# Step-size projection on three column parts of TensorE, with the turn as the sum, and TensorE's blocks written out

## The edit

The weights of the step sizes get 32 columns for each of the three channel tiles, 12 filled and 20 zero. The three products no longer add up in one place: each writes its own 32 partitions of the bank. ScalarE copies 96 partitions with a bias that is zero outside the first 12. The four transposes become four matmuls against a constant of 96 rows and 12 columns whose ones add the three parts. The weights and the biases are cleared once at the start. On TensorE the loop over blocks 1 to 5 is replaced by seven blocks written out behind block 0.

```diff
+K_SUM = K_M96 + 1
+NK = K_SUM + NH
@@
+    for h in range(NH):
+        k[h:CT * PART:PART, K_SUM + h] = 1
@@
-        w_dt = sb("w_dt", [P, CT, NH])
+        w_dt = sb("w_dt", [P, CT, PART])
@@ dt_pe
             for k in range(CT):
-                mm = nc.tensor.matmul(ps[0:NH, it.bank("d"), :], w_dt[:, k, :], xs_[:, k, bass.ds((it.i + 1) * TB, TB)],
-                                      start=(k == 0), stop=(k == CT - 1))
+                mm = nc.tensor.matmul(ps[PART * k:PART * (k + 1), it.bank("d"), :], w_dt[:, k, :],
+                                      xs_[:, k, bass.ds((it.i + 1) * TB, TB)], start=True, stop=True)
@@ turn_dt_pe
             for c in range(NC):
-                mm = nc.tensor.transpose(ps[:, YB, EX + c * NH:EX + (c + 1) * NH], dt_row[0:NH, c * CH:(c + 1) * CH],
-                                         ident[0:NH, 0:NH])
+                mm = nc.tensor.matmul(ps[:, YB, EX + c * NH:EX + (c + 1) * NH],
+                                      dt_row[0:CT * PART, c * CH:(c + 1) * CH], kf[0:CT * PART, K_SUM:K_SUM + NH],
+                                      start=True, stop=True)
@@ TensorE's program
                 block_pe(pe, b, 0)
-                with pe.Fori(1, NB - 2) as i:
+                for i in range(1, NB):
                     block_pe(pe, b, i)
-                block_pe(pe, b, NB - 2)
-                block_pe(pe, b, NB - 1)
@@ take_row
-            nc.scalar.activation(dt_row[0:NH, :], ps[0:NH, it.bank("d"), :], ACT.Identity,
-                                 bias=beta[0:NH, XT_ + NT:XT_ + NT + 1]).then_inc(s["row_ready"], 1)
+            rows = slice(0, CT * PART)
+            nc.scalar.activation(dt_row[rows, :], ps[rows, it.bank("d"), :], ACT.Identity,
+                                 bias=beta[rows, XT_ + NT:XT_ + NT + 1]).then_inc(s["row_ready"], 1)
@@ VectorE, once at the start
+            step(V.memset(w_dt[:], 0.0))
+            step(V.memset(beta[:], 0.0))
@@ VectorE, once a sample
-                    ins = V.tensor_scalar(w_dt[:, k, :], w_dt_raw[:, k, :], gn_ab[:, k, 0:1], None, ALU.mult)
+                    ins = V.tensor_scalar(w_dt[:, k, 0:NH], w_dt_raw[:, k, :], gn_ab[:, k, 0:1], None, ALU.mult)
```

More of the change, by code:

```diff
@@ L66 @@
 K_M96 = K_EPS + 1
-NK = K_M96 + 1
+K_SUM = K_M96 + 1
+NK = K_SUM + NH
 B_ID, B_BIG, B_SEL = 0, 128, 256
@@ L800, in beta_pe @@
                             if m == XT_ + NT:
-                                rows, w = NH, w_dt[:, k, :]
+                                rows, w = NH, w_dt[:, k, 0:NH]
                             else:
```

## The program it belongs to

```python
useq = u.reshape(B, C, L).transpose(0, 2, 1)          # C = 384 channels, L = 4096 pixels
zxbcdt = useq @ in_proj_w.T
z = zxbcdt[..., :D_INNER]                             # 768
xBC = zxbcdt[..., D_INNER:D_INNER + CONV_DIM]         # 768 + 64 + 64, then a 3x3 convolution and silu
dt = jax.nn.softplus(zxbcdt[..., D_INNER + CONV_DIM:] + dt_bias)   # 12 heads: the step size
...
dA = dtc * A                                          # A = -exp(A_log)
dA_cs = jnp.cumsum(dA, axis=2)
Lmat = jnp.exp(dA_cs[:, :, :, None, :] - dA_cs[:, :, None, :, :])
att = jnp.einsum('bcihn,bcjhn->bcijh', Ch, Bh) * Lmat * dtc[:, :, None, :, :]
...
y = (y - mu) / jnp.sqrt(var + EPS) * norm_w + norm_b
out = (y * z) @ out_proj_w.T
```

## The kernel as it stood

| | |
|---|---|
| median of 3 runs | 5375.62 us (5369.95 to 5380.03) |
| the profiled execution's own time | 5375.66 us |
| its span in the profile | 5373.9 us |
| mean granted TensorE clock | 0.941 |
| TensorE matmul busy | 4811.9 us, 90%, 20834 instructions |
| VectorE busy | 3426.5 us, 64% |
| ScalarE busy | 2689.7 us, 50% |
| GpSimd (POOL) busy | 1796.8 us, 33% |
| chain that ended last, by engine | PE 65%, DVE 13%, issue 13%, ACT 5%, POOL 2% |

### Profiler output for the unedited kernel

One profiled execution on the slowest core, in us unless ns is written; L12 is line 12 of the kernel. 1 busy time (PEld: TensorE's weight loads), 2 busy tenths in 40 slices (PEclk: granted clock), 3 DMA queues, 4 the chain that ended last, 5 costly groups with the idle time before them and its releaser, 6 DMA issues.

```text
span 5373.9 us, 76236 instructions
## 1 busy us (share of the span) xinstructions
PE 4811.9 (90%) x20834; PEld 2332.6 (43%) x20834; DVE 3426.5 (64%) x5932; ACT 2689.7 (50%) x4718; POOL 1796.8 (33%) x2200
## 2 busy tenths in 40 slices
PE   5999799998799879999879987999987998799997
PEld 3333444444433344444443334444444333444443
DVE  4553688784455378878445537888844553787884
ACT  2444466663344456566334445656523443565652
POOL 2000355454200135555320013555532001355553
PEclk9999799999799979999979997999997999899998
DMA  2000000000100000000000000000000000000000
GB/s 88 0 0 0 3 17 14 28 14 26 36 0 0 0 3 17 14 27 14 28 34 0 0 0 5 14 18 24 15 29 32 0 0 0 5 14 22 20 20 32
DMA packets 35583, 82.80 MB, mean 15 GB/s; under 512 B 4640, under 2 KB 4864, under 8 KB 34304
## 3 DMA queue, kind: packets, MB, share of 16 engines
q1 hardware_dynamic: 35328, 79.91, 4.4%
HBM read 46.34 MB, written 25.17 MB: 13 GB/s over the span
## 4 chain that ended last, share of the span: by engine, by line
PE 65%; DVE 13%; issue 13%; ACT 5%; POOL 2%; DMA 1%; DVEq 0%; ACTq 0%; SPq 0%; POOLq 0%
PE ps L460 16%; PE ps L623 10%; PE ps L610 8%; PE ps L433 5%; PE ps L545 4%; PE ps L444 4%; PE ps L407 3%; DVE ps L1559 2%; PE ps L710 2%; PE ps L705 2%; DVE arena L1689 2%; PE ps L675 1%; DVE arena L1643 1%; ACT arena L1156 1%; PE ps L723 1%
## 5 line engine op out<-in xcount | busy, mean ns | idle before, releaser
L460 PE MATMUL ps<-arena 128*97 128x512 f32 x2048 | 1057.9, 600 | 45.4 <-ACT arena L1143 45.4
L1143 ACT ACTIVATE arena<-ps 128x512 f32<-128x512 f32 x1024 | 604.3, 596 | 832.0 <-PE ps L444 829.8
L1559 DVE SCALAR_TENSOR_TENSOR ps<-arena,vec,ps 128x512 f32<-128x512 f32 x1344 | 915.1, 749 | 53.1 <-ACT ps L1049 47.6
L1490 DVE TENSOR_REDUCE maxes<-ps 128x1 f32<-128x512 f32 x896 | 592.1, 687 | 440.7 <-PE ps L407 436.8
L871 ACT ACTIVATE arena<-ps 128x384 f32<-128x384 f32 x768 | 373.0, 486 | 702.6 <-PE ps L676 492.8
L1408 POOL TENSOR_TENSOR x_sample<-x_sample,arena 128x512 f32 x96 | 121.6, 1267 | 1657.2 <-ACT arena L1134 1657.2
L545 PE MATMUL ps<-x_sample,w_in 128*128 (+2 forms) x1344 | 627.0, 605 | 4.9 <-ACT arena L1035 1.9
L1296 POOL TENSOR_TENSOR arena<-arena 128x384 f32<-128x384 f32 x256 | 292.0, 1141 | 792.0 <-ACT arena L871 792.0
L623 PE MATMUL ps<-arena,w_out 128*128 128x512 f32 x1152 | 526.7, 608 | 20.9 <-DVE arena L1899 20.9
L610 PE MATMUL ps<-x_sample,w_in 128*128 (+1 forms) x1152 | 523.2, 598 | 0.0
L460 PEld LDWEIGHTS ps<-arena 128*97 128x97 f32 x2048 | 326.3, 165 | 368.2 <-ACT arena L1143 167.0
(11 more groups left out here) (202 smaller groups left out, 7320.1 us busy)
## 6 DMA issues: line engine op xcount, KB each, us to landing
out<-x_sample SPq DMA_DIRECT2D x96, 256.0 KB, 2.0
x_sample<-x SPq DMA_DIRECT2D x96, 256.0 KB, 3.1
w_in<-win SPq DMA_DIRECT2D x4, 2496.0 KB, 11.9
arena<-arena SPq DMA_DIRECT2D x64, 128.0 KB, 2.4
x_sample<-x SPq DMA_DIRECT2D x3, 2048.0 KB, 12.4
arena<-wproj SPq DMA_DIRECT2D x4, 576.0 KB, 4.4
w_out<-wout SPq DMA_DIRECT2D x1, 1152.0 KB, 18.5
kf<-consts SPq DMA_DIRECT2D x1, 619.0 KB, 16.8
```

Source lines behind the costliest of these rows:

```text
L460: mm = nc.tensor.matmul(ps[0:97, bass.ds(out_bank(qb), 1), :].rearrange("p a n -> p (a n)"), v_t[:, st - 1, :], p_sb[:, (st - 1) % 4, :], ...
L1143: nc.scalar.activation(p_sb[:, st % 4, :], ps[:, st % 2, :], ACT.Exp, scale=QK ** -0.5).then_inc(s["exps"], 1)
L1490: V.tensor_reduce(maxes[:, n // NB, n % NB:n % NB + 1], ps[:, 2 + n % 2, :], AX.X, ALU.max)\
L1559: ins = V.scalar_tensor_tensor(shaped(acc[:, t, :], ROWS, W) if last else bank, pre[:, t, dy:dy + ROWS, dx:dx + W], vec[:, V_CW + 9 * t + ...
```

## A guess before measuring

TensorE was taken as almost always busy, with a stretch per block set by VectorE. Projection 0.92 us less, turn 0.64 more: net 0.28 in 32 blocks, 9 us, partly lost, plus a few us for the loop: 5368 us, range 5342 to 5388.

## Measured

Run time stayed within half a per cent, down by 0.34%.

| | before | after |
|---|---|---|
| median | 5371.88 us, 7 runs | 5353.78 us, 7 runs |
| ratio | | 0.9966, 95% interval 0.9955 to 0.9977 |
| span of the profiled execution | 5373.9 us | 5352.0 us |
| TensorE matmul busy | 4811.9 us, 20834 instructions | 4779.7 us, 20962 instructions |
| a steady block, turn of the parts to turn of the parts | 90.95 us | 90.17 us |

The kernel became 0.34% faster, 18 us. A steady block is a step between two turns of the parts from block 2 to block 6 of a sample, four steps in each.

The account below looks back on a forecast made before the run.

Parts of the forecast that it names:

- The size of the projection's saving: TensorE's step-size projection: three column parts take four lengths, 1.83 us where six passes took 2.75, saving 0.92 us.
- all three at once: Larger-gain case for the projection: two lengths, 0.92 us, net 1.19 us a block, 38 us, about 5338 us.
- The turn: On TensorE four one-pass transposes (0.41 us) become eight passes with 128-column weight loads (1.05 us): 0.64 us more.
- That VectorE sets the stretch around the projection: Part of the saving only lengthens TensorE's wait before the turned parts, already ending 24 times on VectorE, 18.0 us.
- Writing out the blocks: Writing out TensorE's loop brings a few us; the chain shows no gap where the loop turns.

## Review

### Why the time fell by 18 us, and where the prediction was off

**Main cause.** The step-size projection on three 32-column parts takes 0.99 us of TensorE where it took 2.68, because its three products run at the same time: their first passes start at 786.978, 786.985 and 786.991 us, their second ones together at 787.43 to 787.45. With the products put back into one part and all else as changed, the kernel took 5396.79 us (ratio to before 1.0044) instead of 5353.78 (0.9966), and a steady block 91.53 us instead of 90.17. So the parts alone are worth about 42 us by the ratios. The kernel gained less, because the longer turn (the step that brings the 12 rows to pixels by heads and now also sums the parts) takes back 0.56 to 0.59 us a block (with the four transposes of before, which leave out two thirds of the sum, the kernel took 5332.33 us, ratio 0.9922, and a block 89.58 us). The balance of a steady block: 90.95 - 1.69 (projection) + 0.56 (turn) + 0.35 (a new wait, below) = 90.17.

**The forecast as a whole.** It expected 5368 us, from 5342 to 5388, and most likely no change beyond 0.2%; the kernel came to 5353.78 us, 0.34% faster. The time lies in that range, but not by the sum that led to it: the sum had 0.92 us less projection and 0.64 us more turn, 0.28 us in each of 32 blocks, part of it lost. Measured were 1.69 less, 0.56 more and 0.35 lost in a wait that the sum didn't have, 0.78 us. Part of the error in the projection (0.77 us a block too little saved) was offset by the wait that was left out, and that is luck.

**The size of the projection's saving: wrong, 0.92 us forecast, 1.69 measured.** The forecast read from the state products (four passes of 192 columns on two halves in 0.55 us) that only the second pass of one product overlaps the first of the next, and gave the three parts four lengths. Its step was to scale a pass by its columns: 192/512 of 0.46 us is 0.17, and three of those make 0.52. But the trace of the kernel before has the four starts, 886.586, 886.593, 886.799 and 886.806 us: two pairs, 0.21 us apart. Long passes of the projection started 0.43 us apart for 512 columns; so these short ones cost more per column, and a total fitted the wrong order as well as the right one. The forecast gave all three at once, a projection of 0.92 us, as the way in which the gain would be larger; that is what happened (0.99). The 38 us that it put to this didn't come: it left out the new wait and counted 32 full blocks. The Trainium skill ("TensorE: Matmul & The Clock Gate", "Measured speedup vs the span model") gives 2.38 times for three column tiles with 512 columns. This case shows 2.68/0.99 = 2.7 times, in float32 with two passes a product, and goes by that.

**The turn: right.** Forecast 0.64 us more from the variance sums, eight passes with 128-column weight loads in 1.05 us; the listed time went from 0.41 to 1.06, from start to next start from 0.35 to 0.91, and the block pays 0.59.

**That VectorE sets the stretch around the projection, so that part of the saving is lost in TensorE's wait for VectorE's last split, before it turns the three bf16 parts: wrong.** That wait went from 18.0 us to 19.5 in all, and to 19.9 when the turn was made cheaper still; in a steady block it was 0.42 us before and 0.41 after, and only the first of each sample grew, from 2.6 us to 3.0 or more. The reading came from the chain of waits of the kernel before, which goes around the projection (and leaves TensorE only behind the six products of an input projection, here at 789.90, not at ScalarE's piece before them, as the forecast read it):

```profile
787.04 2.86 PE ps L545 x6
789.92 0.70 ACT arena L1035
790.64 0.64 ACT arena L937
791.44 1.34 POOL arena L1268
792.78 4.29 issue
...
797.16 1.73 issue
...
799.89 0.51 POOL arena L1306
800.40 5.24 issue
...
805.90 0.57 issue
```

Here the chain had followed GpSimd's order back, and "issue" of 4 and 5 us says that it knew no releaser: GpSimd was idle there, and the chain doesn't say what it waited for. TensorE in the same stretch has no wait listed from 792.50 to 812.3 us. Of a block of 90.98 us it was busy for 86.68, and the 4.3 us of idle time lay in a few waits that moved along with it: when TensorE came earlier, what released it came earlier too. In the profile after, the chain goes over the projection (877.21) and the turn (885.37), and TensorE's share of the chain rose from 65% to 71% while "issue" fell from 13% to 8%. But that share doesn't tell either: with the four transposes of before, and with one order changed on GpSimd (below), it was 62% and 64%, with 12% "issue", though both kernels were faster. What tells is TensorE's idle time: 4.3 us of a steady block before, with the blocks written out alone, with the products back in one part and with the order changed on GpSimd, and 4.6 us in the two kernels with the new wait. So the block followed what TensorE had to do, not what the chain with long "issue" pieces went over.

**Something was lost, elsewhere.** Of the 1.69 us, 0.35 went at the y products of unit 1 (the second of a block's eight units), where TensorE got a wait whose releaser the profile doesn't show. They need the decayed C, a product that GpSimd makes. Before, GpSimd had it done at 890.90 us and TensorE came to them at 891.37; now TensorE came earlier and waited, because GpSimd first did another product, the weighted x, for 1.47 us, which it starts only behind VectorE's scaled x. With those two exchanged on GpSimd alone the wait was gone, the block took 89.82 us and the kernel 5342.15 (0.9942).

**Writing out the blocks: right, a few us.** Alone it gave 0.9989 (0.9980 to 0.9998), 5.5 us by the medians; the steady block changed by 0.03 us. The rest went with a slightly higher granted clock (0.941 to 0.944 against 0.938 to 0.942), and whether writing out causes that is open.

**What isn't explained to the microsecond.** In the profiled execution after, the step from block 5 to block 6 took 91.5 us in three samples and 93.1 in the fourth, and not 90.17; the granted clock of that stretch fell to 0.98 and 0.96, a few us of it at the lower of the two levels, 1.2 GHz instead of 2.4. Before, it did so in two samples of four, with the products back in one part in all four, and in the profiles with the turn of before and with the decayed C first in none. The two steps in the profile after (window, its us, busy us of the engines, granted clock before the last two columns):

```profile
924.57:1014.74 90.17, 85.58 (x455) 43.83 (x455) 75.30 (x136) 55.62 (x99) 48.49 (x59) 1.00 0.07 21
1014.74:1106.22 91.48, 87.14 (x455) 45.07 (x455) 75.88 (x136) 55.36 (x99) 48.24 (x59) 0.98 0.07 21
```

Such dips cost 1.3 us each in most of these places. And only the four steps from block 2 to block 6 of a sample are steady: the step from 6 to 7 lost 0.4 to 0.6 us, and the two first ones took 71.2 to 73.5 and 77.6 to 78.7 us before, 71.3 to 71.4 and 77.7 after, at a granted clock of 0.78 to 0.91, so that the gain can't be read there. That is why 0.78 us times the blocks doesn't give the 18 us between the medians, and why the kernels with the turn of before and with the decayed C first gained more than their steady blocks tell. What makes the clock fall just there was not tried.

### What to carry to other kernels

Products with few output columns that add up in one place can be laid beside each other on TensorE; here three took 0.99 us where each had taken a third of 2.68, and the sum came back as a matmul against ones in a turn that was needed anyway. Price that turn too: a one-pass transpose that becomes a two-pass float32 matmul gave back a third of the saving. And read overlap from the starts of single passes, not from a group's total; where the chain shows "issue" of several us on one engine, look which other engine has no gap there before calling work off the path.

### What the runs showed of the hardware that was not expected

GpSimd's product of 128x384 float32 (the weighted x) takes 0.83 us in 183 of 256 cases and 1.4 to 1.6 us in 73. The long ones begin while VectorE runs a product of two tiles (L1643 before, L1646 after; 128x768). With the decayed C ahead of it in unit 1 it began behind VectorE's product and took 0.83 us there; long ones fell to 37 of 256. The Trainium skill ("SBUF — State Buffer", "Who interferes with whom") says that a VectorE instruction with two SBUF inputs and a GpSimd instruction that reads SBUF exclude each other, and the later one waits. The trace agrees: begun at 791.00 us, with VectorE's product running to 791.78, GpSimd's ended at 792.47, 0.64 us later than its usual 0.83 would give. All 73 long ones began during that product of VectorE and ended 0.69 us after it; none of the 183 short ones began during it. That was seen in the order of starts and not tested by itself.
